# Batch 1's selective scan placed directly behind batch 0's, with the first feed-forward block between two of its states and a key tile every three states

**Profile.** The page is one execution under the profiler, slowest core; times in us unless marked ns, Lnnn a source line. Parts: engine busy times, 40 slices in busy tenths (PEclk is TensorE's granted clock), DMA queues, the critical chain, the costliest instruction groups (busy, mean ns, idle before and its releaser), DMA issues. The chain is left out here.

```text
span 487.7 us, 4867 instructions
## 1 busy us (share of the span) xinstructions
PE 385.0 (79%) x1408; PEld 218.2 (45%) x1408; DVE 384.4 (79%) x665; ACT 255.1 (52%) x440; POOL 241.2 (49%) x252
## 2 busy tenths in 40 slices
PE   1959875987998675947898777987868886799785
PEld 1323321533443234634444344544446665387654
DVE  5989969978499886454799999999947985255466
ACT  2354486442566674523655553555337784433563
POOL 3827655654467793140667665766754624100340
PEclk9979997898999998786999999999989998999979
DMA  7144204220014220000121211000000000000001
GB/s 190 54 130 135 82 15 159 88 86 1 0 35 140 86 84 7 0 1 0 45 81 49 87 49 37 1 1 0 3 0 0 23 0 22 1 0 2 1 0 44
DMA packets 15739, 21.22 MB, mean 44 GB/s; under 512 B 2016, under 2 KB 6944, under 8 KB 15712
## 3 DMA queue, kind: packets, MB, share of 16 engines
q1 hardware_dynamic: 15712, 20.90, 13.2%
HBM read 19.72 MB, written 1.18 MB: 43 GB/s over the span
## 5 line engine op out<-in xcount | busy, mean ns | idle before, releaser
L477 POOL TENSOR_TENSOR prod<-hs,c_all 128x512 f32<-128x512 f32 x128 | 163.8, 1301 | 102.5 <-DVE hs L928 56.0
L1258 PE MATMUL ps<-prod,ident 128*128 128x512 f32 x256 | 128.9, 625 | 10.2 <-DVE y L947 6.1
L634 ACT ACTIVATE ps<-delta,a_sb 128x512 f32<-128x512 f32 x128 | 88.1, 692 | 85.9 <-DVE hs L928 84.7
L914 DVE TENSOR_TENSOR dbu<-ps,du 128x512 f32<-128x512 f32 x128 | 81.6, 679 | 15.4 <-PE ps L1252 15.2
L928 DVE TENSOR_TENSOR_SCAN hs<-ps,state,dbu 128x512 f32<-128x512 f32 x64 | 78.2, 1265 | 6.0 <-issue 6.0
L928 DVE TENSOR_TENSOR_SCAN hs<-ps,dbu 128x512 f32<-128x512 f32 x64 | 74.5, 1204 | 8.1 <-issue 8.1
L1258 PEld LDWEIGHTS ps<-prod,ident 128*128 128x128 f32 x256 | 49.7, 198 | 57.7 <-issue 35.8
L431 POOL TENSOR_TENSOR rstd<-var_eps,minus_half 128x4 f32<-128x4 f32 (+1 forms) x15 | 16.3, 1089 | 98.5 <-DVE var_eps L802 93.2
L1252 PE MATMUL ps<-b,bsel 96*128 96x512 bf16 x64 | 25.8, 403 | 41.4 <-DVE dbu L914 39.6
L1319 PEld LDWEIGHTS ps<-w_sb,u 128*128 128x128 f32 x256 | 36.0, 209 | 20.5 <-DVE u L978 12.4
L1311 PE MATMUL ps<-xnT,w_sb 128*128 128x512 f32 x64 | 38.6, 699 | 7.9 <-DVE y L947 3.3
(11 more groups left out here) (123 smaller groups left out, 512.1 us busy)
## 6 DMA issues: line engine op xcount, KB each, us to landing
c_all<-c_scratch SPq DMA_DIRECT2D x32, 512.0 KB, 3.6
out_dram<-x_tok SPq DMA_DIRECT2D x4, 256.0 KB, 2.3
x_tok<-ttn_a_hidden_states_dram SPq DMA_DIRECT2D x2, 256.0 KB, 2.9
convw_sb<-in_L_attn_a_conv_w_dram SPq DMA_DIRECT2D x1, 512.0 KB, 4.7
x_tok<-ttn_a_hidden_states_dram SPq DMA_DIRECT2D x1, 512.0 KB, 4.7
w_sb<-in_L_ffn_W_dram SPq DMA_DIRECT2D x2, 256.0 KB, 3.7
win_sb<-in_L_attn_a_W_in_dram SPq DMA_DIRECT2D x1, 256.0 KB, 3.7
wout_sb<-in_L_attn_a_W_out_dram SPq DMA_DIRECT2D x1, 128.0 KB, 2.9
```

The source lines that it names most:

```text
L477: g.tensor_tensor(prod[:, sl, :], hs[:, sl, :], c_row, ALU.mult).then_inc(prod_ready, 1)
L634: s.activation(ps[:, DA + h, :], delta[:, b, h, c * CH:(c + 1) * CH], ACT.Exp, scale=a_sb[:, h, bass.ds(i * NPT + r, 1)]).then_inc(dA_read ...
L914: v_.tensor_tensor(dbu[:, (2 * r + h) % SLOTS, :], ps[:, BB, :], du[:, b, h, c * CH:(c + 1) * CH], ALU.mult)\
L1258: mm(ps[:, YY + h, :], ident[:, :], prod[:, (2 * r + h) % SLOTS, :], start=is0(i) and r == 0, stop=True, skip_group_check=True).then_inc(y ...
```

**Old kernel.**

| what | value |
|---|---|
| time, median of three (lowest to highest) | 487.37 us (486.23 to 492.34) |
| the profiled execution's own time | 489.46 us, span 487.7 us |
| busy: TensorE (PE) | 385.0 us, 79% |
| busy: VectorE (DVE) | 384.4 us, 79% |
| busy: ScalarE (ACT) | 255.1 us, 52% |
| busy: GpSimd (POOL) | 241.2 us, 49% |

**Reference program.**

```python
def _selective_scan(u, delta, A, Bm, Cm, Dp):
    def step(h, inp):
        d_t, B_t, C_t, u_t = inp
        dA = jnp.exp(d_t[..., None] * A)
        h = dA * h + (d_t * u_t)[..., None] * B_t[:, None, :]
        y = jnp.einsum('ben,bn->be', h, C_t)
        return (h, y)
    ...
# feed-forward block
hidden = jnp.einsum('bsd,df->bsf', x, W1) + b1
imag = w_imag * jnp.sin(theta + hidden * 0.1)
act = jax.nn.relu(hidden + quantum_phase * imag * 0.1)
ffn = jnp.einsum('bsf,fd->bsd', act, W2) + b2
# attention
scores = jnp.einsum('bie,bje->bij', q, k) / sqrt_d
attn = jax.nn.softmax(scores, axis=1)
att = jnp.einsum('bij,bie->bje', attn, v)
# the whole
x = x + mamba(_layernorm(x))
x = x + ffn(_layernorm(x))
x = x + att(_layernorm(x))
x = x + ffn(_layernorm(x))
```

**Patch.** Batch 1's states 0 to 3 now follow batch 0's last state without a break (the row of B is fetched across the border). Batch 0's first feed-forward block comes between the scans of states 3 and 4; it writes to PSUM banks 2, 1, 0 and sums in 5 and 6, so that the running sums of batch 1 can stay in banks 3 and 4. Inside it, the chain of the second half's norm is spread over the units, and its normalisation moves from GpSimd to VectorE. The norms, query, key and value products behind it run beside the scan's states 4 to 9. The attention's key tiles begin at state 9 (of 32) and come every three states instead of four, read directly from the keys without a copy by GpSimd; the last one's row maximum stands behind the last scan, with its probabilities, transposes and product after that. GpSimd's second norm ahead of the second feed-forward block (batch 1's first half) stands behind its last products.

```diff
 DA, BB, YY, SIDE = 0, 2, 3, 5
 UP, SUM = (1, 2, 4), (0, 3)
+UP_AMID, SUM_AMID = (2, 1, 0), (5, 6)
+
+
+AMID = 4
+OUT_AFTER = 3
+FIRST_KEY, PER_KEY = 9, 3
+SCAN1 = range(AMID, NCH * NST)
+
+
+def key_of(s, phase):
+
+    J = (s - FIRST_KEY - phase) // PER_KEY
+    return J if 0 <= J < TILES and (s - FIRST_KEY - phase) % PER_KEY == 0 else None
 
...
@@ -511,26 +514,20 @@
                 for n in range(NST):
                     products(q, n // NPT, n % NPT)
                     beside(NST * q + n)
+            for n in range(AMID):
+                products(NCH, n // NPT, n % NPT)
             add_b2(0)
-            normalise(1)
+            root(ROOTS_FIRST + 1)
             add_b2(1)
             normalise(2)
-            normalise(3)
-            pool.wait_ge(side_copied, DONE["qkv", (0, 1)])
-            key_tile(0, 0, True)
-            for q in range(NCH, 2 * NCH):
-                def tile(i, first):
-                    J = i + (q - NCH) * NPT
-                    for r in range(NPT):
-                        products(q, i, r)
-                        if first == "last" and q > NCH and r % 2 == 0:
-                            normalise(4 + r // 2)
-                        if r == 1 and not (q == 2 * NCH - 1 and first == "last"):
-                            key_tile(J + 1, i * P + ((q - NCH) * NPT * P + P), False)
-                tile(0, "first")
-                for i in range(1, NST // NPT - 1):
-                    tile(i, "")
-                tile(NST // NPT - 1, "last")
+            for k in SCAN1:
+                n = k % NST
+                products(NCH + k // NST, n // NPT, n % NPT)
+                if k == AMID:
...
                         mamba_out(q - 1)
 
+            act.wait_ge(du_ready, NCH + 1)
+            for n in range(AMID):
+                decays(NCH, n // NPT, n % NPT)
+
             def aside(n):
-                if n == 3:
+                if n == 1:
                     mamba_out(1)
                 elif n == 4:
                     half_turned(1)
+                elif n == 5:
+                    s.activation(zs[:, 1, :, :], zs[:, 1, :, :], ACT.Silu).then_inc(z_ready, 1)
             silu_sin_tables()
             ffn((0, 1), aside)
             exp_tables()
-            half_turned(2)
-            qkv_copies(0, 0)
-            half_turned(3)
-            act.wait_ge(out_read, 2)
-
-            for q in range(NCH, 2 * NCH):
-                act.wait_ge(du_ready, q + 1)
-
-                def tile(i, first, first_tile, out_copy=False):
-                    J = i + (q - NCH) * NPT
-                    for r in range(NPT):
-                        decays(q, i, r)
-                        if r == 2:
-                            probabilities(J, 0, SIDE, 0 if first else 1)
-                        if out_copy and r == 1:
-                            mamba_out(q - 1)
-                        if first and r == 0:
-                            qkv_copies(0, 1)
-                        if q > NCH and first_tile and r == 0:
-                            last_states(q - 1)
-                        if r == 3:
-                            pT_copy(J, 0, SIDE, SIDE + 1, 0 if first else 1)
-                tile(0, q == NCH, True)
-                tile(1, False, False, q > NCH)
-                for i in range(2, NST // NPT):
-                    tile(i, False, False)
+            act.wait_ge(q_ready, 2 * FC)
+
+            for k in SCAN1:
+                q, n = NCH + k // NST, k % NST
+                if n == 0:
+                    act.wait_ge(du_ready, q + 1)
+                decays(q, n // NPT, n % NPT)
+                if q > NCH and n == 0:
+                    last_states(q - 1)
+                if k == AMID + 3:
+                    half_turned(2)
+                elif k == AMID + 4:
+                    qkv_copies(0, 0)
+                    half_turned(3)
+                elif k == AMID + 5:
+                    qkv_copies(0, 1)
+                elif q > NCH and n == 4:
+                    mamba_out(q - 1)
+                J = key_of(k, 2)
+                if J is not None:
+                    probabilities(J, 0, SIDE, 1 if J else 0)
+                J = key_of(k, 3)
+                if J is not None:
+                    pT_copy(J, 0, SIDE, SIDE + 1, 1 if J else 0)
+            probabilities(TILES - 1, 0, SIDE, 1)
+            pT_copy(TILES - 1, 0, SIDE, SIDE + 1, 1)
             silu_sin_tables()
             half_turned(4)
...
@@ -842,6 +843,12 @@
                         dve.wait_ge(xn_ready, 2 * BATCH + i)
                     moments_part(k, b, lo, hi)
 
+            def half_normalise(i):
+                _, b, h = HALVES[i]
+                dve.wait_ge(side_filled, turned_out(i))
+                root_known(ROOTS_FIRST + i)
+                normalise(b, xn, rstd, h * HT, (h + 1) * HT, xn_ready, HT)
+
             def norm_step(b, p):
 
...
-                    dve.wait_ge(out_read, g_ + 1)
-                    if norm == "norm4":
-                        v_.engine_nop().then_inc(x_final, 1)
-
                 n_units = len(units)
-                for n in range(n_units + 4):
+                for n in range(n_units + (1 if groups[0] == 0 else 4)):
...
@@ -1080,48 +1088,49 @@
                         gate(q - 1)
                     if q and n == 8:
                         add_mamba(q - 1)
-                if q < NCH - 1:
-                    first_drive(q + 1)
+                first_drive(q + 1)
+
+            for n in range(AMID - 1):
+                scan_state(NCH, n // NPT, n % NPT)
+                if n == 0:
+                    gate(NCH - 1)
+            scan(NCH, (AMID - 1) // NPT, (AMID - 1) % NPT)
 
             def aside(n, j):
-                if j:
-                    return
-                if n == 1:
-                    gate(NCH - 1)
-                elif n == 3:
+                if (n, j) == (1, 2):
                     add_mamba(NCH - 1)
                     half_norm(1)
-                elif n == 10:
-                    half_norm(2)
+                elif (n, j) == (2, 3):
+                    half_normalise(1)
             ffn((0, 1), aside)
-            half_norm(3)
-
-            first_drive(NCH)
-            for q in range(NCH, 2 * NCH):
-                def tile(i, first, first_tile, last):
-                    J = i + (q - NCH) * NPT
-                    for r in range(NPT):
-                        scan_state(q, NST // NPT - 1 if last else i, r)
-                        if last and q > NCH:
-                            if r == 2:
-                                add_mamba(q - 1)
-
-                            if r % 2 == 0:
-                                half_norm(4 + r // 2)
-                        if q > NCH and first_tile and r == 1:
-                            gate(q - 1)
-                        if r == 1:
-                            row_max(J, 0, SIDE)
-                        if r == 2 and not first:
-                            add_attention(J - 1, 0, SIDE + 2)
-                        if r == 3:
-                            invert_sum(J, 0, 0 if first else 1)
-                tile(0, q == NCH, True, False)
-                for i in range(1, NST // NPT - 1):
-                    tile(i, False, False, False)
-                tile(NST // NPT - 1, False, False, True)
-                if q < 2 * NCH - 1:
+            drive(NCH, AMID // NPT, AMID % NPT)
+            half_norm(2)
+
+            for k in SCAN1:
+                q, n = NCH + k // NST, k % NST
+                scan_state(q, n // NPT, n % NPT)
+                if k == AMID:
+                    add_out(1)
+                    half_norm(3)
+                elif q > NCH and n == 1:
+                    gate(q - 1)
+                elif q > NCH and n == 6:
+                    add_mamba(q - 1)
+                elif k == NCH * NST - NPT:
+                    half_norm(4)
+                elif k == NCH * NST - 2:
+                    half_norm(5)
+                J = key_of(k, 1)
+                if J is not None:
+                    row_max(J, 0, SIDE)
+                    if J:
+                        add_attention(J - 1, 0, SIDE + 2)
+                J = key_of(k, 2)
+                if J is not None:
+                    invert_sum(J, 0, 1 if J else 0)
+                if n == NST - 1 and q < 2 * NCH - 1:
                     first_drive(q + 1)
+            invert_sum(TILES - 1, 0, 1)
 
             def norm_aside(i, turn0, n, j):
 
...
@@ -1266,31 +1275,33 @@
             def scan_state(q, i, r):
 
                 state_n = i * NPT + r if isinstance(i, int) else None
-                if state_n == 0 and q % NCH == 0:
+                if state_n == 0 and q == 0:
                     pe.wait_ge(b3_ready, q + 1)
                     b_row(q, 0, 0)
                     b_row(q, 0, 1)
-                if state_n == 0 and q % NCH:
+                if state_n == 0 and q:
                     b_row(q, 0, 1)
-                if state_n != NST - 2 and state_n != NST - 1:
```

(129 more changed lines are left out.)

4 lines of the change are left out of this document (3 added, 1 removed).

**Predicted.** The prediction took VectorE to set the pace whenever it is fed. From 487.4 us it took off 17 us of idle time and added 4.5 us given back, about 475 us, range 467 to 484.

**After the run.** Run time stayed within half a per cent, down by 0.49%.

The kernel takes 484.68 us (median of 20 executions, 483.48 to 486.71) against 487.56 us before (median of 20, 485.85 to 492.70); the ratio is 0.9951, with a 95% interval of 0.9934 to 0.9968. It is faster by half a percent, where 475 us, some 2.5% less, were forecast, and lies just above the range of 467 to 484 us. Every ratio in this document leaves out executions that took over 1.5% longer than the fastest of the same kernel in the same group, so that a ratio is not the quotient of two medians and ratios of different groups do not compare.

The account below looks back on a forecast made before the run.

Parts of the forecast that it names:

- about 17 us won in and around the feed-forward block: From batch 0's scan end to batch 1's second state: some 10 of VectorE's 26.7 us idle stay, gaining about 17 us.
- 4.5 us given back behind it and in added work: About 4 us for the last key tile's chain behind the last scan, half a microsecond for the moved normalisation.
- the two waits for the first rows of B and of the second state: Before batch 1's scan: VectorE's waits of 7.3 us (first row of B) and 3.7 us (second state) should go, 11 us together.
- the norms and query products would hide beside the scan: Batch 1's scan: norms and query products move beside it and are hidden; no loss was counted there.
- The strongest way to the other side: Batch 1's scan: denser tiles and moved products make TensorE stall it half a microsecond in most of 28 states; near 490 us.
- some 10 us of idle time would remain in the first stretch: From batch 0's scan end to batch 1's second state: some 10 of VectorE's 26.7 us of idle time stay.
- The term for filling the pipeline, the silu and the restart: Around the feed-forward block: filling the pipeline, ScalarE's silu and restarting the scan keep 5 to 6 us of VectorE idle.
- The 4 us kept for the norm chain: In the feed-forward block: VectorE's 6.7 us wait for the second half's norm chain shrinks to 4 us.
- the last key tile would cost about 4 us behind the last scan: Ahead of the second feed-forward block: exponential (1.1 us), eight transposes (1.0 us), PSUM copies and handovers lie open, about 4 us.
- VectorE's work would grow by half a microsecond: VectorE takes over a small normalisation from GpSimd, costing half a microsecond; its other work stays as it is.

Follow-up runs that it names:

- the kernel with three of the edits: Row of B ahead at the chunk border, gate a state earlier and output copy behind the probabilities, together in the changed kernel; 483.66 us, 0.9962 of before.

**Why the prediction was wrong.**

The forecast counted about 17 us won in and around the feed-forward block, nothing lost in batch 1's scan, and 4.5 us given back behind it and in added work. The main cause of the miss: the change won 12.7 us of VectorE's idle time in and around the feed-forward block and lost 10.1 us in batch 1's scan, where VectorE was idle for 11.2 of 125.6 us afterwards and 1.1 of 124.5 us before. The loss stands at four places where an engine waits in program order: 1.8 us behind the query, key and value products, 3.0 us for a row of B at the border of the two chunks, 3.3 us behind the gate (VectorE's product that frees the PSUM banks of the running sums), 2.3 us behind ScalarE's copy of the output projection. Single edits of the order removed the second, all but 0.3 us of the third and all but 0.8 us of the fourth; the first is read from TensorE's timeline alone, where the next row of B starts at 252.83 us behind the last of the products and a wait of 0.68 us for ScalarE's copy of them.

- **That the two waits for the first rows of B and of the second state would go, 11 us:** right. Neither is in the trace of the changed kernel. The second, 3.7 us, was read a little wrong: what came late was ScalarE's decay, which stood behind its copies of the query, key and value products (copy at 233.03 us, decay at 233.51, scan at 234.29), not TensorE's own work for that state.
- **That the norms and query products would hide beside the scan, and the scan stay as full as it was:** this is the step that failed. The scan was put at no loss and lost 10.1 us; the waits at the four places add up to 10.4. With the row of B asked for one state earlier at the border, and the new chunk's first product put ahead of the old chunk's last scan, the wait of 2.98 us went and the stretch from VectorE's last preparation of B for batch 1 to the second block's start was 3.2 us shorter in its trace; with the gate one state earlier alone, 3.3 us shorter. With the output copy behind the probabilities alone, the wait of 2.32 us fell to 0.76, but the stretch gained nothing, since the last tile's product ran at the lower clock. With all six edits together (these three, two in the feed-forward block's order and the key tiles a state earlier) the scan's idle time was 4.8 us and the kernel took 473.2 us, with a key tile every three states as before the edits.
- **The strongest way to the other side, that the tiles' density would stall the scan by half a microsecond in most states:** right that TensorE blocks in program order, and its size, up to 14 us, was nearer to the scan's 10.1 than the forecast's nothing; wrong about where. It is no average load: the changed kernel's last eleven scans of a state, with a tile every three, show no wait of VectorE, and in the kernel with all edits VectorE was busy 90.5 of 92 us over seven tiles while TensorE was busy 78.9 at full clock. What stalls is a tile that starts where the next row of B is asked for late, sums that stand behind a gate, or probabilities that stand behind a copy. At the gate the clock has a share that no run separates: TensorE, idle for 3.15 us, did the sums and transposes behind it at 0.50 of full speed, 2.7 us longer than at full speed.
- **That some 10 us of idle time would remain in the first stretch:** 13.9 remained. The term for filling the pipeline, the silu and the restart was put at 5 to 6 us; the start of the block alone cost 6.6 us (4.08 and 2.51), since TensorE did the output projection (1.95 us) ahead of the first unit's product and one state's sums (1.0 and 1.9 us) ahead of the second's. With the two products put ahead of them alone, these waits fell to 2.8 us and the stretch by 5.8 us, of which some 1 us is a shorter wait behind the gate that the edit does not touch. The 4 us kept for the norm chain measured 3.3, the silu 1.8.
- **That the last key tile would cost about 4 us behind the last scan:** the mechanism was right; it measured 2.7 us (10.50 us from the last scan to the second block against 7.77).
- **That VectorE's work would grow by half a microsecond:** it grew by 1.1 us (154.3 to 155.3 in the stretch); the normalisation moved from GpSimd takes 1.11 us.

By the traces the changed stretch itself gained 0.55 us; the medians differ by 2.9 us. In the traced executions the code that is the same in both kernels took 0.5 us less ahead of the stretch and 1.9 us less behind it, where the mean granted clock from 400 to 440 us was 1.00 instead of 0.96. Whether that share of the gain belongs to the change, by what it leaves TensorE's clock at, or to the executions that were traced, stays open.

**What to carry to other kernels.**

Work that is moved beside a full loop is not hidden by the loop's free share: an engine that serves the loop in program order must have handed out the next pieces before it begins the moved work, so look at each border of the loop (chunk change, gate, copy) for the place where its lead is one step instead of two. Put the consumer's first need ahead of such work before judging the density. And when single edits of 2 to 3 us are judged in a kernel whose untouched parts vary by as much, cut the traces at the same pieces of work and compare the stretch.

**What was not expected of the hardware.**

- TensorE's granted clock decided as much as an edit of 2 us. After an idle stretch (0.40 us busy in 5) the four sums behind the gate took 3.78 us at 0.50 of full speed, 1.2 GHz, where they take 1.88 us at full speed. The Trainium skill, "TensorE: Matmul & The Clock Gate", section "What's actually happening", says that the throttled state is the default and activity releases it; this trace agrees: the clock stood at 0.50 from 290 to 295 us, while TensorE was busy throughout, and at 0.96 in the next 5.
- Shorter waits elsewhere did not keep the clock up: in the kernel with three of the edits the last tile's 16 matmuls ran 3.75 us instead of 2.02 and took back 2 us of what the edits gave.
- The unchanged code from the second block's first step to the end took 118.4 to 123.1 us in the traces of these kernels, the two longest (123.1 us, with the silu moved alone and with the key tiles moved alone) with a clock of 0.87 from 400 to 440 us. Single executions of the kernel before lay between 480.84 us (clock 0.956) and 493.73 us (0.925).
